# GpSimd takes the products of the state with q, and TensorE spreads the next v ahead of the outputs

### What does this kernel compute?

```
def step(s, inp):
    q_, w_, k_, v_, a_, b_ = inp
    sa = einsum('bhij,bhj->bhi', s, a_)
    s = s * w_ + sa[..., None] * b_ + v_[..., None] * k_
    return s, einsum('bhij,bhj->bhi', s, q_)
```

### Which lines change?

The products of the state with q go from VectorE's list to GpSimd's, ahead of the additions of `vk` of the next step, with the waits that this needs; behind the last step, they are the last of GpSimd's work. In TensorE's list the spread of the next v and the outputs of the last step change places.

```diff
--- before.py
+++ after.py
@@ -1980,13 +1980,23 @@
             def _(pool):
                 for b in range(B):
                     pool.memset(S[:, b, 0:RS], 0.0).then_inc(started, 1)
+                def prod_q(s):
+                    if s:
+                        pool.wait_ge(y_mm, s)
+                    for b in range(B):
+                        pool.wait_ge(c_s, 2 * s + b + 1)
+                        pool.tensor_tensor(pq[:, b], S[:, b], rows(xp, b, 2 * RS, s), ALU.mult).then_inc(q_s, 1)
+
                 for s in range(CS):
+                    if s:
+                        prod_q(s - 1)
                     pool.wait_ge(vk_s, 2 * s + 2)
                     for b in range(B):
                         if s:
                             pool.wait_ge(q_s, 2 * (s - 1) + b + 1)
                         pool.wait_ge(a_s, 2 * s + b + 1)
                         pool.tensor_tensor(S[:, b, 0:RS], S[:, b, 0:RS], vk[:, :, b], ALU.add).then_inc(d_s, 1)
+                prod_q(CS - 1)
 
             @block.tensor
             def _(pe):
@@ -2016,10 +2026,10 @@
                             ins = pe.matmul(ps_sa[b][:, RS * m:RS * (m + 1)].rearrange("p i c -> p (i c)"), headsum,
                                             pa[b][:, RS * m:RS * (m + 1)].rearrange("p i c -> p (i c)"), start=True, stop=True)
                         ins.then_inc(sa_mm, 1)
+                    if s + 1 < CS:
+                        spread_v(s + 1)
                     if s:
                         outputs(s - 1)
-                    if s + 1 < CS:
-                        spread_v(s + 1)
                 outputs(CS - 1)
 
             @block.scalar
@@ -2033,12 +2043,6 @@
 
             @block.vector
             def _(dve):
-                def prod_q(s):
-                    if s:
-                        dve.wait_ge(y_mm, s)
-                    for b in range(B):
-                        dve.tensor_tensor(pq[:, b], S[:, b], rows(xp, b, 2 * RS, s), ALU.mult).then_inc(q_s, 1)
-
                 dve.wait_ge(heads_in, 16)
                 for b in range(B):
                     dve.tensor_copy(S[:, b, RS:2 * RS], sel[:, W_EYE:W_EYE + RS].unsqueeze(2).to_broadcast([P, RS, CB])).then_inc(started, 1)
@@ -2048,8 +2052,6 @@
                         if s:
                             dve.wait_ge(c_s, 2 * (s - 1) + b + 1)
                         dve.tensor_tensor(pa[b][:], S[:, b], rows(a4, b, 2 * RS, s), ALU.mult).then_inc(a_s, 1)
-                    if s:
-                        prod_q(s - 1)
                     for i in range(2):
                         dve.wait_ge(v_mm, 2 * s + i + 1)
                         if s:
@@ -2062,9 +2064,9 @@
                         dve.wait_ge(u_s, 2 * s + b + 1); dve.wait_ge(d_s, 2 * s + b + 1)
                         dve.tensor_tensor(S[:, b], S[:, b], ub[b][:], ALU.add).then_inc(c_s, 1)
                 dve.wait_ge(c_s, 2 * CS)
-                prod_q(CS - 1)
                 for b in range(B):
                     dve.wait_ge(ends, b + 1)
+                    dve.wait_ge(q_s, 2 * (CS - 1) + b + 1)
                     dve.tensor_tensor(S[:, b], S[:, b], e_end[:, b].unsqueeze(1).to_broadcast([P, 2 * RS, CB]), ALU.mult)
```

### What does the profiler show before the change?

The page is one execution under the profiler, slowest core; times in us unless marked ns, Lnnn a source line. Parts: engine busy times, 40 slices in busy tenths (PEclk is TensorE's granted clock), DMA queues, the critical chain, the costliest instruction groups (busy, mean ns, idle before and its releaser), DMA issues. The chain is left out here.

```text
span 5713.6 us, 105779 instructions
## 1 busy us (share of the span) xinstructions
PE 5094.9 (89%) x37146; PEld 3553.8 (62%) x37146; DVE 3760.4 (66%) x8878; ACT 2786.0 (49%) x6575; POOL 2259.2 (40%) x1588
## 2 busy tenths in 40 slices
PE   5999999999899999999988998996568787998998
PEld 3776777767676776767765655653135575664665
DVE  5656656566556656556557857855679946875884
ACT  1444444444344444444437856853420024884882
POOL 2424334243324424344236725732432214752761
PEclk7999999999999999999989999997679957998998
DMA  3000000000000000000010000000000000000000
GB/s 112 5 7 7 4 7 4 7 7 4 9 4 7 4 7 6 5 7 4 7 32 1 0 24 5 0 1 6 0 8 1 1 1 29 0 23 5 0 0 15
DMA packets 170269, 53.58 MB, mean 9 GB/s; under 512 B 142224, under 2 KB 166160, under 8 KB 169232
## 3 DMA queue, kind: packets, MB, share of 16 engines
q1 hardware_dynamic: 168736, 49.54, 3.7%
q10 hardware_dynamic: 1392, 2.20, 0.1%
HBM read 41.21 MB, written 10.49 MB: 9 GB/s over the span
## 5 line engine op out<-in xcount | busy, mean ns | idle before, releaser
L342 PE MATMUL gd_ps<-gd_taps,gd_xwin 128*128 128x512 f32 x2048 | 906.5, 598 | 8.0 <-ACT gd_qT L528 8.0
L342 PEld LDWEIGHTS gd_ps<-gd_taps,gd_xwin 128*128 128x128 f32 x2048 | 382.4, 190 | 465.1 <-issue 445.6
L787 POOL TENSOR_TENSOR gd_o_rn<-gd_tmp,gd_mhalf 128x8 f32<-128x8 f32 x64 | 103.5, 1635 | 1200.5 <-DVE gd_tmp L706 1200.5
L551 ACT ACTIVATE gd_X<-gd_ps 128x512 f32<-128x512 f32 x512 | 268.2, 633 | 548.5 <-PE gd_ps L384 548.2
L1298 ACT ACTIVATE L_ffn_s<-L_ffn_s,L_ffn_nb,L_ffn_r 128x128 f32<-128x128 f32 x1024 | 419.4, 482 | 3.1
L683 DVE TENSOR_TENSOR gd_Z<-gd_ps,cst 128x256 f32<-128x256 f32 x384 | 163.0, 425 | 331.0 <-PE gd_ps L422 265.0
L1118 POOL TENSOR_TENSOR L_ffn_t<-L_ffn_t 128x512 f32<-128x512 f32 x128 | 190.4, 1488 | 397.4 <-DVE L_ffn_t L1339 397.4
L781 POOL TENSOR_TENSOR gd_gate<-gd_gate,gd_norm_w 128x2048 f32<-128x2048 f32 x32 | 145.1, 4535 | 484.2 <-ACT gd_gate L516 484.2
L384 PE MATMUL gd_ps<-cst,gd_gV 128*128 128x128 f32 x2048 | 265.4, 278 | 54.3 <-DMA gd_gV<-gd_inverses 33.4
L384 PEld LDWEIGHTS gd_ps<-cst,gd_gV 128*128 128x128 f32 x2048 | 226.3, 143 | 78.1 <-ACT gd_decay L546 75.1
L516 ACT ACTIVATE gd_v<-gd_ps 128x512 f32<-128x512 f32 x128 | 76.4, 597 | 406.2 <-PE gd_ps L342 406.2
(11 more groups left out here) (377 smaller groups left out, 13295.1 us busy)
## 6 DMA issues: line engine op xcount, KB each, us to landing
L_ffn_sb_rope<-in_rope SPq DMA_DIRECT2D x4, 2048.0 KB, 8.2
gd_tap_row<-in_L_attn_conv_v SPq DMA_DIRECT2D x2, 2048.0 KB, 7.0
gd_blocks<-gd_nA SPq DMA_DIRECT2D x256, 16.0 KB, 1.7
gd_Z<-gd_blocks SPq DMA_DIRECT2D x32, 128.0 KB, 2.0
gd_inverses<-gd_Z SPq DMA_DIRECT2D x32, 128.0 KB, 1.7
gd_gV<-gd_inverses SPq DMA_DIRECT2D x256, 16.0 KB, 2.0
L_ffn_sb_wqkv<-in_L_ffn_wqkv SPq DMA_DIRECT2D x4, 768.0 KB, 8.9
gd_tap_row<-in_L_attn_conv_q SPq DMA_DIRECT2D x1, 2048.0 KB, 15.2
```

The lines of the kernel that those rows point to most:

```text
L342: ins = pe.matmul(ps[4 + i % 2][:], xwin[:, t:t + P] if i < 8 else xwin[:, PAD:PAD + P], taps[:, t, 512 * SLICE[i]:512 * (SLICE[i] + 1)] i ...
L551: act.activation(heads(X, gi).rearrange("p h x -> p (h x)"), ps[4 + gi][:], ACT.Copy).then_inc(x_s.sem, 1)
```

### How long did it take before?

| | before |
|---|---|
| median of 3 runs | 5712.55 us |
| span of the profiled execution | 5713.6 us |
| TensorE matmul busy | 5094.9 us (89%) |
| VectorE busy | 3760.4 us (66%) |
| ScalarE busy | 2786.0 us (49%) |
| GpSimd busy | 2259.2 us (40%) |
| the stage of the steps | from about 4215 to 4560 us of the span |

### Did it help?

Slower: a run takes 1.0% more time than it did.

| | before | after |
|---|---|---|
| median | 5713.53 us (4 runs, 5711.51 to 5719.94) | 5771.65 us (4 runs, 5769.98 to 5773.94) |
| ratio, 95% interval | | 1.010 (1.0085 to 1.0116) |
| span of the profiled execution | 5713.6 us | 5772.0 us |
| VectorE / GpSimd busy | 3760.4 / 2259.2 us | 3773.9 / 2442.8 us |

The kernel became 58 us slower; 25 us faster was forecast, and the range (5674 to 5702) missed it. VectorE's busy time did not fall by the 77 us of the 64 q products that left it (1.21 each): it rose by 13.5.

What follows compares the result with a forecast made beforehand. VectorE bounds the steps before; after, a chain over two steps does, 9.6 us a step, with neither VectorE nor GpSimd alone the bound. 5712.5 - 28 + 2.5 gives about 5687 us, between 5674 and 5702 8 times in 10.

Steps and rivals of the forecast that it cites:

- VectorE bounds the steps of the kernel before: In the 32 steps before the change: VectorE busy 325.96 of 326 us, ten instructions and 10.5 us a step.
- GpSimd takes a q product in about 2.4 us: q products on GpSimd: 1024 columns put between 1.48 us (512) and 4.28 (2048); 4.8 us a step, 7.3 with additions.
- VectorE's turn is 8.2 us: In the steps: giving away the two q products, 2.35 us a pair, leaves VectorE about 8.2 us a step.
- the chain over two steps: Steps: q products, addition, state updates, a product, head sums, spread of v, outputs; 18.85 us, 19.25 with hand-overs.
- One buffer of q products and the outputs last: In the steps: q products of s-1 wait for outputs of s-2, made last by TensorE; 9.6 us a step.
- 25.5 was the sum: Whole kernel: 28 us gained over 31 steps, 2.5 us given back by the last products on GpSimd.
- The strongest way to the other side: Steps: both engines slowed reading the state; product 3.6 us, addition 1.5, step 10.9, kernel about 5730; slower had 0.08.

### Why was the prediction wrong?

The main cause of the measured outcome: with the q products (state times q, `pq`) on GpSimd, they and VectorE's a products (state times a, `pa`) run at the same time, both with two operands from SBUF, and then the two engines take turns. The a product grew from 1.21 to 2.32 us in the mean (3.36 where it overlaps fully), the q product from 2.36 alone to 2.90. A step of 10.52 us became 11.95, which is 44 of the 58 us. With the a product reading one operand from PSUM, and nothing moved in any engine's list, the kernel took 5687.06 us, less than before, and a step 9.76.

The Trainium skill states this on its page "SBUF — State Buffer", section "Who interferes with whom": a VectorE instruction with two SBUF inputs contends with a GpSimd instruction that reads SBUF, and the lock is exclusive for a whole instruction, while one with at most one SBUF input, outside the 2-port modes, is left alone. The traces agree on both sides: 3.36 beside 1.21 us for the a product with two operands from SBUF, 1.21 us with one from PSUM, and ends of a and q products that alternate, each a product 1.1 us behind the q product before it.

Step by step, as the prediction had it:

- VectorE bounds the steps of the kernel before, 10.5 us each: right. Only its list counts there: TensorE's new order alone left VectorE busy for 325.96 of 326 us and the time at 5710.19 us.
- GpSimd takes a q product in about 2.4 us, worked out from multiplications of 512 and 2048 columns: right in size for the instruction alone, 2.36 us, with luck in it. Both rows it was worked out from were means of instances with and without VectorE's two-operand instructions beside them: the 1.48 us of 512 columns is the middle of 1.25 and 1.70, and the 4.28 of 2048 columns holds instances from 3.70 to 6.96. So the contention lay in the rows that the forecast used (columns: least, median and most ns of one, then two instructions that overlap):

```profile
L1944 POOL TENSOR_TENSOR wkv_xp<-wf_r,wf_hw x8: 1253/1480/1705, 3989.0 to 4200.7; 128x512 f32<-128x512 f32 x8
L1917 DVE TENSOR_TENSOR x2T<-wf_mix,wf_hk x8: 679/1211/1744, 3992.4 to 4202.9; 128x512 f32<-128x512 f32 x8
...
4200.69 1.70 POOL L1944 TENSOR_TENSOR wkv_xp<-wf_r,wf_hw 128x512 f32<-128x512 f32 x1
4201.19 1.74 DVE L1917 TENSOR_TENSOR x2T<-wf_mix,wf_hk 128x512 f32<-128x512 f32 x1
```

- Without the q products VectorE's turn is 8.2 us, and in the chain over two steps the q products take 4.8, the first a product 1.2 and the state updates 2.55 us: this is the step that failed. It let VectorE and GpSimd overlap at no cost. Measured where they overlap, the q products took up to 6.30 us a pair, one a product 3.36 and the state updates 3.34. The durations were read where GpSimd was mostly idle (77.74 of 326 us busy), and used for a schedule in which it is busy for 254.80 of 374. In two steps (24.06 us between slow a pairs, 4270.00 to 4294.06) VectorE's own work is 16.56 us by the old distances from start to start (twice 2.27 for the a pair, 1.20, 2.26 and 2.55). To it come 4.3 us for the slow a pair, about 0.7 for state updates beside GpSimd's additions, 1.98 of waiting for those additions, and some 0.5 around the waits for head sums: 24.0.
- One buffer of q products and the outputs last make a chain over two steps, 9.6 us a step: right as a mechanism, but only for a kernel that was not the one forecast. With the a product reading one operand from PSUM a step took 9.76 us, and GpSimd began the q products each time just as TensorE's outputs ended. Its state updates still read twice from SBUF and took 3.2 to 3.3 us a pair where 2.55 was counted. That this kernel took 5687.06 us where 5687 was the forecast is luck to that exactness: its executions ranged from 5675.94 to 5698.52 us, the steps gained 24 us where 25.5 was the sum, and the stage behind them was 11 us longer than in the trace before.
- The strongest way to the other side is that both engines slow each other: the right mechanism, priced at 3.6 us a q product and nothing for VectorE's a product, and given 8 in 100. The q product took 2.9; the price lay with VectorE. No row stood behind so small a chance. Besides the lines above, the steps of the kernel before held a warning too: VectorE's state update, alone among its instructions of that shape, ranged from 1.21 to 1.49 us, and it alone had a GpSimd instruction beside it and two operands from SBUF:

```profile
L2063 DVE TENSOR_TENSOR wkv_S<-wkv_S,ws_ub x64: 1210/1216/1492, 4221.8 to 4549.8; 128x1024 f32<-128x1024 f32 x64
```

(Columns: least, median and most ns of one.) The b product, beside the same GpSimd additions with one operand in PSUM, stayed at 1.21.

The lower clock of TensorE (0.92 of full speed in the steps in place of 1.00) is no cause: with the wait filled by matmuls that nothing reads it was 1.00 again, and the step still 11.95 us; that kernel stood 50 us above before. The order on TensorE is none either (0.9994 alone). With the q products moved alone the kernel took 5757.93 us and a step 12.06: the whole loss of the steps. Of the 58 us between the two traces, 44 lie in the steps, 12 in the stage behind them, and under 2 elsewhere. The length of that stage (191 or 205 us) varied between kernels with and without the contention, and went with TensorE's granted clock there (0.59 to 0.60 in the short ones, 0.53 to 0.54 in the long); why the clock differed stays open.

### What carries over to other kernels?

In this kernel, work moved from a full VectorE to a mostly idle GpSimd was only off its path where VectorE's instructions beside it didn't take two operands from SBUF. So list for each instruction that will overlap where its operands lie, and add the times of those with two, where otherwise the longer would count. Where one operand came from PSUM, the overlap was free here; where not, a wait that kept the two apart was cheaper than the overlap (a step of 11.62 us with it, 11.95 without), though dearer than no move at all (10.52). Each GpSimd instruction in these overlaps read two operands from SBUF; one with a single operand was not tried. A duration read beside an idle engine is a price for that schedule only; an instruction whose least, median and longest instance stand apart tells where to look, and its mean is then no price.

### What did the runs show of the hardware?

- Two operands from SBUF on each engine: a GpSimd product of 128x1024 in f32 takes 2.36 us alone and a VectorE product 1.21; two of each overlapped took 7.37 us from the first start to the last end, against 7.1 for the sum (a state update of VectorE ran beside the first 0.8 us of it). With one VectorE operand in PSUM, 4.68 us for the same four.
- The loss has a rhythm, as the timeline reads: a long a pair (6.64 us from 4270.00) delays the outputs so much that the next q products start 1.57 us after the next a products have begun; these are nearly done by then and stay short (2.35 us); so long and short steps alternate.
- An instruction that waits for the other engine in this way is shown as busy, not as idle: VectorE's busy time rose by 13.5 us with 64 fewer instructions, and only the durations in its groups told why.
- TensorE's granted clock, 1.00 (2.4 GHz) in the steps before, was 0.92 over the steps after: a mix of the two levels. It fell to 0.50 (1.2 GHz) behind waits of 4.2 us for the a products, and the eight head sums there took 5.40 or 6.73 us in place of 3.70. It stayed at 1.00 with 3.6 us of matmuls that nothing reads in that wait. The row of the kernel after for such a stretch:

```profile
4393.70:4397.00 3.30, 3.30 (x4) 1.19 (x5) 3.30 (x2) 0.00 (x0) 2.12 (x1) 0.50 0.00 0
```
